# A graph network on one core: the places of eight steps loaded as sixteen 32-bit offsets

## The chip, the cores and the metric

The kernel runs on one core of a Trainium2 chip. The metric is the time of one execution on the device in microseconds (us), lower is better; the figure of a kernel is the median of several runs.

## What is computed

The reference is four layers of a graph network on 50,000 nodes with 128 features and 50,000 edges, sorted by target node. The last layer, to which this change belongs, is three hops of the same propagation:

```python
norm = dinv[src] * dinv[dst]
x = user_emb
acc = x
for _ in range(N_LAYERS):                       # 3
    x = _lgconv(x, src, dst, norm, n)           # segment_sum(x[src] * norm, dst)
    acc = acc + x
return acc / (N_LAYERS + 1)
```

The third layer ends in a sum of the same kind (`segment_sum(msg, col)`). So four times over, the rows of a table of 50,000 x 128 floats are fetched by the edges' sources and summed by the edges' targets.

## The kernel before

Nodes and edges are padded to 392 tiles of 128. A **step** is one matmul that adds one edge tile's 128 fetched rows into one node tile's 128 sums; since the edges are sorted by target, 784 steps cover all pairs that meet (392 edge tiles and 392 node tiles, walked like a merge). Which pair a step takes depends on the data, so the kernel computes it on the chip.

Early in the kernel (around 600 us, scope `mp`) VectorE works out, for each step, the edge tile's place in a ring of 32 tiles (`clamp_i & 31`) and the node tile's place in PSUM's 32 tiles (`node_i & 31`): `place_i`, copied to bytes in `place_8`, written to DRAM (`step_tab`) and read back as one row on one partition, `step_row`, 16 values for each group of eight steps. `LEAD` is 32, `TPG` 4, `IPG` 2, `GROUPS` 98, `D` 128.

Four passes use these places, from about 5100 us to the end: `p0` (end of the third layer), `p1`, `p2`, `p3` (the hops). Every pass has the same class `Merge` and runs on five engines at once, with no order among them but semaphores:

- POOL, `gathers` (line 1876): 98 groups of four indirect DMAs, each fetching 128 rows into a slot of `ring`. It may run eight groups ahead of the steps done (`steps`), a count that it reads from `ring_row` into a register (line 1869).
- ScalarE, `widen` (line 1892): for each four steps, widens a 0/1 matrix of bytes `s8` to floats in `hot`. It waits for the gathers that these steps need and for free PSUM banks; both counts are loaded from `need_row` into two registers (line 1886).
- PE, `sums`: for each group of eight steps, one load of 16 registers from `step_row` (line 1899), then eight matmuls (line 1907), each with its slot of `ring` and of `acc` addressed by two of the registers. A matmul of 32-bit floats shows as two MATMUL and two LDWEIGHTS records.
- VectorE: when the last step of a group of four node tiles is done (a count from `node_row`, one register, line 1916), it scales the sums out of PSUM, adds them to the running total and clears the bank; in `p0` it also works out the norm of the next layer.
- SP: the loads and stores of whole groups.

A pass needs 98 register loads on PE (392 in all), 784 matmuls (3136 in all) and 392 gathers. The edges are denser at low node numbers, so that the first steps of a pass use up edge tiles quickly, and the later ones node tiles.

The addresses are computed on PE's sequencer between the matmuls. In the built program the register arithmetic of one matmul is one instruction (FUSED_REGOPS in the trace), holding all of its operations, here called members.

Of the kernel before, what the change touches and what calls it, by code (L numbers as in the profile page):

```python
# [7 lines left out]
I32 = mybir.dt.int32  # L8
U8 = mybir.dt.uint8
U16 = mybir.dt.uint16  # L10
ALU = mybir.AluOpType
# [4 lines left out]
D = 128  # L16
# [3 lines left out]
TPG = 4  # L20
ROWS = TPG * P
GROUPS = 98
# [14 lines left out]
IPG = ITERS // GROUPS  # L37
LEAD = RING * TPG
KEPT = "built on the chip from counts that the shapes bound"
# [275 lines left out]
def build(nc, a, out):  # L315
    a = order_edges(nc, a)
    ctx = ExitStack()
    with ctx:
        R = Scope(nc, ctx, "r")
        dram = lambda name, shape, dt=F32: nc.dram_tensor(name, shape, dt).ap()  # L320
# [18 lines left out]
        dpad_tab = dram("dpad_tab", (TILES + 1, P), I32)  # L339
        ends_tab = dram("ends_tab", (2, TILES))  # L340
        cnt_tab = dram("cnt_tab", (NPAD,))
        step_tab = dram("step_tab", (GROUPS, IPG * 2 * TPG), U8)
        need_tab = dram("need_tab", (GROUPS, IPG * 2), U16)
        ring_tab = dram("ring_tab", (GROUPS, 1), U16)
        node_tab = dram("node_tab", (GROUPS, 1), U16)
# [6 lines left out]
        eps = R.sb("eps", [P, 1])  # L352
        src_i = R.sb("src_i", [P, TILES], I32)
        gcn_b, dinv_b, hop_b, quarter_b = (R.sb(n, [P, TILES]) for n in ("gcn_b", "dinv_b", "hop_b", "quarter_b"))
        step_row = R.sb("step_row", [1, GROUPS, 2, IPG * TPG], U8)
        need_row = R.sb("need_row", [1, ITERS, 2], U16)
        ring_row = R.sb("ring_row", [1, GROUPS], U16)
        node_row = R.sb("node_row", [1, GROUPS], U16)
# [2 lines left out]
        R = Scope(nc, early, "r")  # L361
# [90 lines left out]
        with ExitStack() as c2:  # L452
            S = Scope(nc, c2, "s")
# [51 lines left out]
            for k in range(3):  # L505
                w = a[f"L1_gnn_W_att_{k + 1}"]
# [6 lines left out]
            for b in range(TPG):  # L513
                n = min(GROUPS, full - b * GROUPS)
                o = b * GROUPS * P
# [12 lines left out]
            with nc.Block() as block:  # L528
                @block.sync
                def _(sp):  # L530
                    for dst, src in loads:
                        sp.dma_start(dst, src).then_inc(loaded, 16)
                    sp.wait_ge(filled, 3)
                    for dst, src in pads:
                        sp.dma_start(dst, src).then_inc(loaded, 16)
                    sp.wait_ge(loaded, 16 * (len(loads) + len(pads)))
# [123 lines left out]
            with ExitStack() as c3:  # L660
                N0 = Scope(nc, c3, "n0")
                x = N0.sb("x", [P, 2, TPG, D])
                h = N0.sb("h", [P, 2, TPG, D])
# [167 lines left out]
        with ExitStack() as c2:  # L831
            S = Scope(nc, c2, "mp")
# [8 lines left out]
            tile_i, clamp_i, node_i = (S.sb(n, [GROUPS, 2, TPG], I32) for n in ("tile_i", "clamp_i", "node_i"))  # L841
            need_i = S.sb("need_i", [GROUPS, 2, 2], I32)
            place_i = S.sb("place_i", [GROUPS, 2, 2, TPG], I32)
            place_8 = S.sb("place_8", [GROUPS, 2, 2, TPG], U8)
            count_i = S.sb("count_i", [GROUPS, 2, 2], I32)
            count_16 = S.sb("count_16", [GROUPS, 2, 2], U16)
            ring_16, node_16 = S.sb("ring_16", [GROUPS, 1], U16), S.sb("node_16", [GROUPS, 1], U16)
# [6 lines left out]
            loaded, chain, tabled, rooted, turned, fetched, placed, stored = (S.sem(n) for n in (  # L854
                "loaded", "chain", "tabled", "rooted", "turned", "fetched", "placed", "stored"))
            C_TILE = 4
            with nc.Block() as block:
                @block.sync
                def _(sp):
                    sp.dma_start(ends[:, :, :], ends_tab.unsqueeze(0).to_broadcast([GROUPS, 2, TILES])).then_inc(loaded, 16)  # L860
                    sp.dma_start(ring_end[:, :], ends_tab[1].rearrange("(g k) -> g k", k=TPG)).then_inc(loaded, 16)
                    sp.dma_start(cnt_t[:, :, :], cnt_tab.rearrange("(g k p) -> g k p", p=P, k=TPG)).then_inc(loaded, 16)
                    sp.wait_ge(tabled, 1)
                    sp.dma_start(step_tab, place_8[:, :, :, :].rearrange("g w h c -> g (w h c)")).then_inc(stored, 16)
                    sp.dma_start(need_tab, count_16[:, :, :].rearrange("g h w -> g (h w)")).then_inc(stored, 16)
                    sp.dma_start(ring_tab, ring_16[:, :]).then_inc(stored, 16)
                    sp.dma_start(node_tab, node_16[:, :]).then_inc(stored, 16)
                    sp.wait_ge(stored, 64)
                    sp.dma_start(step_row[:, :, :, :].rearrange("o g w c -> o (g w c)"),
                                 step_tab.rearrange("g c -> (g c)").unsqueeze(0)).then_inc(stored, 16)  # L870
                    sp.dma_start(need_row[:, :, :].rearrange("o t w -> o (t w)"),
                                 need_tab.rearrange("g c -> (g c)").unsqueeze(0)).then_inc(stored, 16)
                    sp.dma_start(ring_row[:, :], ring_tab.rearrange("g o -> o g")).then_inc(stored, 16)
                    sp.dma_start(node_row[:, :], node_tab.rearrange("g o -> o g")).then_inc(stored, 16)
                    sp.wait_ge(stored, 128)
# [16 lines left out]
                def _(v):  # L892
# [11 lines left out]
                    v.tensor_copy(node_i[:, :, :], node_f[:, :, :])  # L904
                    v.tensor_scalar(need_i[:, :, 0], tile_c[:, :, TPG - 1], float(TPG), None, ALU.add)
                    link(v.tensor_scalar(need_i[:, :, 1], node_f[:, :, TPG - 1], float(TPG), None, ALU.add))
                    v.tensor_scalar(place_i[:, 0], clamp_i[:, :, :], LEAD - 1, None, ALU.bitwise_and)
                    v.tensor_scalar(place_i[:, 1], node_i[:, :, :], LEAD - 1, None, ALU.bitwise_and)
                    link(v.tensor_scalar(count_i[:, :, :], need_i[:, :, :], 2, None, ALU.logical_shift_right))
                    v.tensor_copy(place_8[:, :, :, :], place_i[:, :, :, :])  # L910
                    v.tensor_copy(count_16[:, :, :], count_i[:, :, :])
                    link(v.tensor_scalar(ring_f[:, :], ring_end[:, TPG - 1:TPG], 1.0, None, ALU.add))
                    link(v.tensor_copy(ring_16[:, :], ring_f[:, :]))
# [51 lines left out]
        with ExitStack() as c2:  # L965
            S = Scope(nc, c2, "e0")
# [161 lines left out]
        with ExitStack() as c2:  # L1128
            S = Scope(nc, c2, "n1")
# [189 lines left out]
        with ExitStack() as c2:  # L1319
            S = Scope(nc, c2, "m1")  # L1320
# [135 lines left out]
        with ExitStack() as c2:  # L1456
            S = Scope(nc, c2, "sd")
# [8 lines left out]
            loaded, scanned, ended, turned, gated, linked, back, carried, fixed, stored = (S.sem(n) for n in (  # L1466
                "loaded", "scanned", "ended", "turned", "gated", "linked", "back", "carried", "fixed", "stored"))
# [42 lines left out]
        with ExitStack() as c2:  # L1510
            S = Scope(nc, c2, "e1")
# [130 lines left out]
        with ExitStack() as c2:  # L1642
            S = Scope(nc, c2, "n2")
# [203 lines left out]
        class Merge:  # L1847
# [36 lines left out]
            def widen(self, act, t):  # L1884

                _, needs = nc.values_load_multi_w_load_instructions(  # L1886
                    need_row[0:1, t, :], engines=[mybir.EngineType.Activation], min_val=1, max_val=GROUPS, skip_runtime_bounds_check_because=KEPT)
                if t >= TPG:
                    act.wait_ge(self.steps, TPG * (t - TPG + 1))
                act.wait_ge(self.arrived, needs[0])  # L1890
                act.wait_ge(self.free, needs[1])  # L1891
                act.copy(self.hot[:, t % TPG, :], s8[:, t, :]).then_inc(self.hot_there, 1)  # L1892

            def sums(self, pe):

                ring = self.ring[:, :].rearrange("p (i d) -> p i d", d=D)
                acc = self.acc[:, :].rearrange("p (j d) -> p j d", d=D)
                for w in range(GROUPS):
                    _, at = nc.values_load_multi_w_load_instructions(
                        step_row[0:1, w, :, :].rearrange("o a c -> o (a c)"), engines=[mybir.EngineType.PE], min_val=0,  # L1900
                        max_val=LEAD - 1, skip_runtime_bounds_check_because=KEPT)
                    for s in range(IPG * TPG):
                        k = s % TPG
                        t = w * IPG + s // TPG
                        if k == 0:
                            pe.wait_ge(self.hot_there, t + 1)
                        ins = pe.matmul(acc[:, bass.ds(at[IPG * TPG + s], 1), :].rearrange("p o d -> p (o d)"),  # L1907
                                        self.hot[:, t % TPG, k * P:(k + 1) * P],
                                        ring[:, bass.ds(at[s], 1), :].rearrange("p o d -> p (o d)"),
                                        start=False, stop=False, skip_group_check=True)  # L1910
                        if k == TPG - 1:
                            ins.then_inc(self.steps, TPG)
# [8 lines left out]
        with ExitStack() as c2:  # L1921
            S = Scope(nc, c2, "p0")
# [13 lines left out]
            x_out = [S.sem(f"x_out{i}") for i in range(HELD)]  # L1936
            s8_in = [S.sem(f"s8_in{c}") for c in range(CHUNKS)]
            blanked, opened, x3_there, sums, moments, root, scaled, centred, z0_there = (S.sem(n) for n in (
                "blanked", "opened", "x3_there", "sums", "moments", "root", "scaled", "centred", "z0_there"))
            with nc.Block() as block:  # L1940
# [29 lines left out]
                def _(v):  # L1970
# [11 lines left out]
                    def refill(g, u, r):  # L1982
                        ready(v, x3_there, g)
                        if g + BANKS < GROUPS:
                            seed(g + BANKS)
                        freed(v, moments, g)
                        for k in range(TPG):
                            ins = v.bn_stats(stats[:, u, k, :], x3[:, g % HELD, k, :])
                        ins.then_inc(sums, 1)
# [141 lines left out]
        with ExitStack() as c2:  # L2131
            S = Scope(nc, c2, "p3")
# [101 lines left out]
```

## Time and profile before

| | us |
|---|---|
| median of 3 runs | 7667.85 |
| lowest, highest | 7660.69, 7672.31 |
| the profiled execution's own time | 7669.78 |
| its span | 7668.1 |
| mean granted TensorE clock of the span | 0.805 |
| PE, VectorE, POOL, ScalarE busy in the span | 5265.4, 4753.5, 3855.7, 2625.5 |

The span is that of the program's instructions; the profiled execution's own time lies 1.7 us above it. Busy time leaves out register, branch and semaphore instructions and the issue of DMAs. A wait "<-issue" is idle time that ended without any other engine's signal in the profile: the engine's own sequencer had not handed over the next instruction. Records with a q behind the engine (PEldq, ACTq, DVEq) are the sequencer's own instructions; PE's stand under the weight load's name.

### The profile page before, as it was taken

To read this page: it belongs to the slowest core of one execution; us is meant where nothing else is said; L and a number is where in the kernel's file an instruction comes from. 1 tells how busy PE (TensorE), PEld (TensorE's weight loads), DVE (VectorE), ACT (ScalarE), POOL (GpSimd) and SP (SyncE) were. 2 spreads that over 40 slices of the span, in tenths; PEclk is the share of its full clock that TensorE was granted. 3 is DMA by queue.
4 is the path that set the end of the run, shared out by engine and by line. 5 is a ranking of instruction groups with operands and counts; after the bars stand their busy time and mean duration, and the time that the engine had idled before them with its cause. 6 is when DMAs were issued, how large, how long until landed. Compare 5 with 4: busy or idle time off the path is not lost. (4 is left out here: it accounts for less than half of the span.)

```text
span 7668.1 us, 108328 instructions
## 1 busy us (share of the span) xinstructions
PE 5265.4 (69%) x26059; PEld 3945.5 (51%) x26060; DVE 4753.5 (62%) x13559; ACT 2625.5 (34%) x5500; POOL 3855.7 (50%) x3845
## 2 busy tenths in 40 slices
PE   4655887999999997866776777755554554554555
PEld 3434665666666665544554444444544544544455
DVE  6985776666666663338998888844781342243267
ACT  3543555333333334432222555532211211221122
POOL 0004665333333326765554777667627744753773
PEclk8886888999999999988888888875665665666566
DMA  5545666444444434434455666655763664566476
GB/s 162 168 139 116 202 201 196 132 131 134 134 134 134 131 112 121 122 109 130 146 150 156 202 204 203 204 156 155 216 175 103 181 183 120 158 184 168 122 203 197
DMA packets 1206395, 1206.73 MB, mean 157 GB/s; under 512 B 227819, under 2 KB 910596, under 8 KB 1205984
## 3 DMA queue, kind: packets, MB, share of 16 engines
q1 hardware_dynamic: 846624, 493.12, 23.4%
q0 software_dynamic: 144512, 337.01, 17.1%
q10 hardware_dynamic: 215040, 374.17, 13.0%
q8 instruction: 77, 1.26, 0.1%
q14 instruction: 142, 1.16, 0.0%
HBM read 647.14 MB, written 559.12 MB: 157 GB/s over the span
## 5 line engine op out<-in xcount | busy, mean ns | idle before, releaser
L1907 PE MATMUL p_acc<-p_ring,p_hot 128*128 x6272 | 1349.1, 400 | 1209.1 <-issue 765.1
L1907 PEld LDWEIGHTS p_acc<-p_ring,p_hot 128*128 128x128 f32 x6272 | 1233.7, 300 | 1325.2 <-issue 1325.2
L1876 POOL DMA_INDIRECT p_ring<-z_tab,r_src_i x1176 | 1120.6, 953 | 813.5 <-issue 325.6
L1892 ACT CAST p_hot<-m_s 128x512 f32<-128x512 uint8 x784 | 483.8, 618 | 2074.3 <-PE p_acc L1907 1138.6
L1218 PE MATMUL n_py<-r_w_agg,n_aggt 128*128 128x384 f32 x3136 | 1076.5, 486 | 1.1 <-DVE n_x L1273 1.1
L1218 PEld LDWEIGHTS n_py<-r_w_agg,n_aggt 128*128 128x128 f32 x3136 | 566.5, 191 | 312.3 <-ACT n_aggt L1303 1.3
L2090 DVE TENSOR_TENSOR p_z<-p_acc,r_hop_b 128x512 f32<-128x512 f32 x196 | 135.6, 692 | 816.3 <-PE p_acc L1907 813.1
L1162 POOL TENSOR_TENSOR n_xc<-n_x,r_c_post 128x512 f32<-128x512 f32 x98 | 125.2, 1277 | 895.0 <-DVE n_x L1261 895.0
L425 ACT ACTIVATE n_h<-n_x,n_ln_shift,n_ln_scale 128x128 f32<-128x128 f32 x1176 | 484.0, 481 | 225.4 <-DVE n_ln_shift L418 225.4
L447 POOL DMA_INDIRECT e_rows<-m_tab,r_src_i x392 | 370.6, 945 | 356.1 <-DVE e_scaled L1559 235.0
L447 POOL DMA_INDIRECT e_rows<-b_tab,r_src_i x392 | 425.1, 1085 | 247.3 <-issue 136.6
L1364 POOL DMA_INDIRECT dn_tab<-m_dlog,r_first_i x392 | 409.8, 1045 | 178.5 <-issue 121.2
L1876 POOL DMA_INDIRECT p_ring<-t_tab,r_src_i x392 | 374.7, 956 | 211.9 <-issue 124.6
L447 POOL DMA_INDIRECT n_agg<-e_tab,r_last_i x392 | 396.4, 1011 | 140.6 <-issue 127.2
L447 POOL DMA_INDIRECT n_sums<-e_tab,r_last_i x392 | 378.0, 964 | 133.8 <-issue 92.9
L1261 DVE SCALAR_TENSOR_TENSOR n_x<-n_py,r_nsc,n_xc 128x128 f32<-128x128 f32 x392 | 110.3, 344 | 465.3 <-PE n_py L1221 465.3
L1571 DVE TENSOR_TENSOR_SCAN e_run<-r_keep,e_run,e_pt 128x512 f32<-128x512 f32 (+1 forms) x294 | 354.4, 1261 | 0.0
L1303 ACT COPY n_aggt<-n_pq 128x512 f32<-128x512 f32 x392 | 211.0, 587 | 359.4 <-PE n_pq L435 359.4
L435 PE MATMUL n_pt<-r_ident,n_h 128*128 128x128 f32 x1176 | 187.7, 284 | 180.9 <-ACT n_h L425 159.3
L435 PE MATMUL e_pt<-r_ident,e_scaled 128*128 128x128 f32 x1176 | 203.2, 303 | 144.4 <-DVE e_run L1571 125.0
L879 POOL IOTA mp_step_no<- 98x8 f32 x1 | 0.1, 138 | 573.5 <-POOLq L162 573.5
L399 DVE BATCH_NORM_STATS2 n_ln_stats<-n_x 128x6 f32<-128x128 f32 x1176 | 256.3, 281 | 39.2 <-DMA n_x<-in_x 29.8
(311 smaller groups left out, 11219.4 us busy)
## 6 DMA issues: line engine op xcount, KB each, us to landing
e_tab<-e_res ACTq DMA_DIRECT2D x98, 1024.0 KB
e_tab<-e_res ACTq DMA_DIRECT2D x98, 776.0 KB
z_tab<-p_z SPq DMA_DIRECT2D x294, 256.0 KB
h_tab<-n_h ACTq DMA_DIRECT2D x196, 256.0 KB, 3.7
n_h<-h_tab SPq DMA_DIRECT2D x196, 256.0 KB
y_tab<-p_total SPq DMA_DIRECT2D x196, 256.0 KB
p_y<-y_tab SPq DMA_DIRECT2D x196, 256.0 KB
n_x<-in_x SPq DMA_DIRECT2D x194, 256.0 KB
```

What stands on the lines that cost most here:

```text
L399: ins = v.bn_stats(self.stats[:, u, k, :], self.src(u)[:, k, :])
L425: ins = act.activation(self.dst(u)[:, k, :], self.src(u)[:, k, :], ACT.Relu, scale=self.scale[:, u, k:k + 1], bias=self.shift[:, u, k:k + 1])
L435: ins = pe.transpose(dst[:, k * P:(k + 1) * P], src[:, k, :], ident[:, :])
L447: pool.indirect_dma_start(out=dst[:, k, :], out_offset=None, in_=table[:, :], in_offset=bass.IndirectOffsetOnAxis(ap=index[:, t:t + 1], ax ...
L1218: pe.matmul(py[k][:, :], aggt[:, q, k * P:(k + 1) * P], w_agg[:, q, :, :].rearrange("p j n -> p (j n)"), start=(q == 0), stop=False, skip_ ...
L1303: act.copy(aggt[:, q, :], pq[q % 2][:, :]).then_inc(q_taken, 1)
L1364: pool.indirect_dma_start(out=dn_tab[:, :], in_=dlog[:, u, k, :], in_offset=None, out_offset=bass.IndirectOffsetOnAxis(ap=first_i[:, t:t + ...
L1571: v.tensor_tensor_scan(t[:, u, :], m[0:n], p[:, :], t[:, 1 - u, ROWS - 1:ROWS], ALU.mult, ALU.add).then_inc(scanned[j], 1)
L1876: pool.indirect_dma_start(out=self.ring[:, slot * D:(slot + 1) * D], out_offset=None, in_=self.table[:, :], in_offset=bass.IndirectOffsetO ...
L1892: act.copy(self.hot[:, t % TPG, :], s8[:, t, :]).then_inc(self.hot_there, 1)
L1907: ins = pe.matmul(acc[:, bass.ds(at[IPG * TPG + s], 1), :].rearrange("p o d -> p (o d)"), self.hot[:, t % TPG, k * P:(k + 1) * P], ring[:, ...
L2090: v.tensor_tensor(z[:, u], merge.bank_rows(g), cols(hop_b, g), ALU.mult).then_inc(z_there, 1)
```

## The change

`step_row` and `step_tab` hold 32-bit integers in place of bytes, so that the 16 values of a group of eight steps take 64 bytes in place of 16. The row starts in both kernels at byte address 25408 of the partition, a multiple of 64. VectorE shifts each place left by 7 bits (times 128) in the instruction that masks it, the copy to bytes goes, and the matmul's operands are addressed by the loaded value itself as an offset in elements, where it was a tile number that had to be multiplied by 128 first.

```diff
-        step_row = R.sb("step_row", [1, GROUPS, 2, IPG * TPG], U8)
+        step_row = R.sb("step_row", [1, GROUPS, 2, IPG * TPG], I32)
...
-            place_8 = S.sb("place_8", [GROUPS, 2, 2, TPG], U8)
...
-                    sp.dma_start(step_tab, place_8[:, :, :, :].rearrange("g w h c -> g (w h c)")).then_inc(stored, 16)
+                    sp.dma_start(step_tab, place_i[:, :, :, :].rearrange("g w h c -> g (w h c)")).then_inc(stored, 16)
...
-                    v.tensor_scalar(place_i[:, 0], clamp_i[:, :, :], LEAD - 1, None, ALU.bitwise_and)
-                    v.tensor_scalar(place_i[:, 1], node_i[:, :, :], LEAD - 1, None, ALU.bitwise_and)
+                    v.tensor_scalar(place_i[:, 0], clamp_i[:, :, :], LEAD - 1, 7, ALU.bitwise_and, ALU.logical_shift_left)
+                    v.tensor_scalar(place_i[:, 1], node_i[:, :, :], LEAD - 1, 7, ALU.bitwise_and, ALU.logical_shift_left)
...
-                    v.tensor_copy(place_8[:, :, :, :], place_i[:, :, :, :])
...
-                ring = self.ring[:, :].rearrange("p (i d) -> p i d", d=D)
-                acc = self.acc[:, :].rearrange("p (j d) -> p j d", d=D)
                 for w in range(GROUPS):
                     _, at = nc.values_load_multi_w_load_instructions(
                         step_row[0:1, w, :, :].rearrange("o a c -> o (a c)"), engines=[mybir.EngineType.PE], min_val=0,
-                        max_val=LEAD - 1, skip_runtime_bounds_check_because=KEPT)
+                        max_val=(LEAD - 1) * D, skip_runtime_bounds_check_because=KEPT)
...
-                        ins = pe.matmul(acc[:, bass.ds(at[IPG * TPG + s], 1), :].rearrange("p o d -> p (o d)"),
+                        ins = pe.matmul(self.acc[:, bass.ds(at[IPG * TPG + s], D)],
                                         self.hot[:, t % TPG, k * P:(k + 1) * P],
-                                        ring[:, bass.ds(at[s], 1), :].rearrange("p o d -> p (o d)"),
+                                        self.ring[:, bass.ds(at[s], D)],
                                         start=False, stop=False, skip_group_check=True)
```

On PE no instruction comes, goes or moves. This is its program at the start of a pass, before (ISA is the fused register instruction, `r_step_row` the row of places):

```order
L1949 MATMUL p_acc<-p_blank 128x512 x8
L1899 TENSOR_LOAD r_step_row
L1907 ISA
L1907 MATMUL p_acc<-p_ring,p_hot 128x128
L1907 ISA
L1907 MATMUL p_acc<-p_ring,p_hot 128x128
```

and after:

```order
L1945 MATMUL p_acc<-p_blank 128x512 x8
L1895 TENSOR_LOAD r_step_row
L1903 ISA
L1903 MATMUL p_acc<-p_ring,p_hot 128x128
L1903 ISA
L1903 MATMUL p_acc<-p_ring,p_hot 128x128
```

On VectorE one row goes in the scope `mp`. Before:

```order
L908 TENSOR_SCALAR mp_place_i<-mp_node_i 98x8
L909 TENSOR_SCALAR mp_count_i<-mp_need_i 98x4
L910 CAST mp_place<-mp_place_i 98x16
L911 CAST mp_count<-mp_count_i 98x4
L912 TENSOR_SCALAR mp_ring_f<-mp_ring_end 98x1
```

and after:

```order
L907 TENSOR_SCALAR mp_place_i<-mp_node_i 98x8
L908 TENSOR_SCALAR mp_count_i<-mp_need_i 98x4
L909 CAST mp_count<-mp_count_i 98x4
L910 TENSOR_SCALAR mp_ring_f<-mp_ring_end 98x1
```

The copy to bytes is gone; the rest stands as it did.

## Rows read from the trace of the kernel before

**Rows 1.** The page's group of the sums' matmuls (busy, mean ns | idle, releaser).
```profile
L1907 PE MATMUL p_acc<-p_ring,p_hot 128*128 x6272 | 1349.1, 400 | 1209.1 <-issue 765.1
```

**Rows 2.** Waits of PE, the first 195 us of the second pass.
```profile
PE p_acc L1907 <- ACT p_hot L1892: 100.3, 27, 32.7
PE p_acc L1907 <- issue: 23.9, 10, 3.1
```

**Rows 3.** Waits of PE, the remaining stretch of the second pass.
```profile
PE p_acc L1907 <- issue: 196.2, 68, 5.1
PE p_acc L1907 <- ACT p_hot L1892: 6.8, 5, 1.4
```

**Rows 4.** Timeline of PE, two groups of eight steps in that stretch.
```profile
start us, us, engine line op out<-in xcount [idle before <-releaser]
...
6007.22 3.78 PE L1907 MATMUL p_acc<-p_ring,p_hot 128*128 x16 [3.55 <-issue]
6013.22 3.78 PE L1907 MATMUL p_acc<-p_ring,p_hot 128*128 x16 [2.22 <-issue]
```

**Rows 5.** Line of the sums, one group of eight steps, PE's sequencer.
```profile
engine op xcount: duration ns min/median/max, first and last start us, forms
L1907 PEldq FUSED_REGOPS  x8: 74/74/74, 6007.1 to 6008.2; - x8
...
L1907 PE MATMUL p_acc<-p_ring,p_hot x5: 421/422/574, 6007.2 to 6008.2; 128*128 x5
```

**Rows 6.** Line of the register load, the two loads around that group.
```profile
L1899 PEldq TENSOR_LOAD <-r_step_row x2: 4713/4832/4952, 6002.1 to 6008.3; - x2
```

**Rows 7.** Line of the register load, whole span.
```profile
L1899 PEldq TENSOR_LOAD <-r_step_row x392: 3783/4364/6879, 5099.6 to 7654.8; - x196
```

**Rows 8.** Line of the register load, from 5952 us to that pass's end.
```profile
L1899 PEldq TENSOR_LOAD <-r_step_row x73: 3784/4852/5942, 5948.5 to 6396.1; - x73
```

**Rows 9.** Other register loads: POOL's, VectorE's, ScalarE's.
```profile
L1869 POOLq TENSOR_LOAD <-r_ring_row x360: 269/276/930, 5137.5 to 7592.5; - x180
...
L1916 DVEq TENSOR_LOAD <-r_node_row x392: 282/292/1122, 5122.5 to 7663.5; - x196
...
L1886 ACTq TENSOR_LOAD <-r_need_row x784: 465/472/1511, 5105.2 to 7650.4; - x196
```

**Rows 10.** Fused register operations of two and three members on PE.
```profile
L103 PEldq FUSED_REGOPS  x138: 37/43/48, 666.2 to 5044.3; - x138
...
L1207 PEldq FUSED_REGOPS  x46: 51/51/62, 1369.3 to 2791.0; - x46
```

**Rows 11.** The gathers of the second pass, first 185 us; then all of it.
```profile
L1876 POOL DMA_INDIRECT p_ring<-z_tab,r_src_i x148: 940/944/956, 5758.4 to 5941.9; - x148
...
L1876 POOL DMA_INDIRECT p_ring<-z_tab,r_src_i x392: 938/944/956, 5758.4 to 6339.4; - x196
...
  PE p_acc L1907: 102.1, 39
```

**Rows 12.** Stretches after the early part: passes one, two and four.
```profile
core 0: us, PE busy (x) PEld busy (x) DVE busy (x) ACT busy (x) POOL busy (x), PEclk, DMA share, GB/s
5285.00:5757.00 472.00, 250.27 (x1200) 231.10 (x1200) 359.39 (x1514) 91.42 (x148) 236.63 (x246) 0.64 0.69 194
5942.00:6410.00 468.00, 256.42 (x1195) 236.82 (x1194) 188.37 (x514) 91.44 (x148) 231.00 (x245) 0.64 0.65 180
7245.00:7668.00 423.00, 244.12 (x1200) 225.20 (x1200) 282.35 (x857) 91.83 (x149) 241.15 (x246) 0.67 0.72 197
```

**Rows 13.** The only 32-bit register loads: a flag, once, on VectorE.
```profile
L286 DVEq TENSOR_LOAD <-ord_flag x1: 551/551/551, 15.3 to 15.3; - x1
L286 DVEq FUSED_REGOPS  x1: 228/228/228, 15.9 to 15.9; - x1
```

**Rows 14.** VectorE where the tables are made.
```profile
606.02 0.20 DVE L910 CAST mp_place<-mp_place_i 98x16 uint8<-98x16 int32 x1
...
623.89 0.21 SPq L869 DMA_DIRECT2D r_step_row<-step_tab  x1
```

More of the change, by code:

```diff
@@ L341, in build @@
         cnt_tab = dram("cnt_tab", (NPAD,))
-        step_tab = dram("step_tab", (GROUPS, IPG * 2 * TPG), U8)
+        step_tab = dram("step_tab", (GROUPS, IPG * 2 * TPG), I32)
         need_tab = dram("need_tab", (GROUPS, IPG * 2), U16)
```

## The prediction

> **What bounds the kernel now.** The change touches only the four passes, which fill the time from 5100 us to the end. First I read the page's group of the sums' matmuls [rows 1]: its engine idles almost as long as the matmuls are busy, and most of that is "issue", not another engine. The waits of PE say where. In the first 195 us of the second pass PE waits for ScalarE's widened matrices, 100.3 us [rows 2], which themselves wait for gathers. In the rest of the pass it waits 196.2 us in 68 places for its own sequencer, and 6.8 us for ScalarE [rows 3]. So each pass has an early part that goes at the pace of the gathers, and a long part that goes at the pace of PE's sequencer.
>
> The timeline shows that second pace: a group of eight steps (16 matmul records) starts at 6007.22, the next at 6013.22, with 3.78 us of matmuls and 2.22 us of idle time in it [rows 4]. The sequencer's own rows give the reason. Its eight register instructions begin within 1.1 us, 6007.1 to 6008.2, at 74 ns each [rows 5], and the load for the next group starts at 6008.3 and takes 4.7 us [rows 6], to 6013.0. The matmuls had ended at 6011.0. A group's period is load + 1.3 us, whatever PE does. Over the span the load takes 3783 ns at least and 4364 in the median [rows 7]; in the sequencer-bound part of the second pass the median is 4852 [rows 8].
>
> How many groups are in this state: 73 loads lie in the second pass from 5952 us on [rows 8]. I count 70 of 98 in each pass, since a few of the first only catch up with the gathers, 280 in all.
>
> What comes next if the sequencer gets faster: POOL. While nothing holds it, 148 gathers start in 183.5 us, 1.248 us each; later they are spread over a longer time, as POOL waits 102.1 us for steps to be done [rows 11]. 392 at full pace are 489 us. VectorE is next in the first pass, 359.39 us busy in the 472 us after its early part [rows 12].
>
> **The change, part by part.**
>
> *The register arithmetic.* Six members in one instruction become four. The price of a member comes from other lines: PE's fused instruction takes 43 ns with two members and 51 with three [rows 10], and 74 with six [rows 5]: 7.7 to 8 ns a member. So four should take about 58.5 ns, 15.4 less. Eight a group: 0.123 us. These instructions run in series with the load, and nothing else is under them: the matmuls that they feed end 2 us before the load does. 280 groups by 0.123 us are 34 us. The bounds: nothing, if the 74 ns are not what spaces them, and two sixths of the 74 ns, 24.7 by 8 by 280 = 55 us. I take 34. In the early parts this gain is worth nothing, since the gathers cover it.
>
> *The load of 16 registers.* This is the big term: 3783 ns at least, 4.2 to 4.9 us usually, 280 times. The number of registers stays 16. 
>
> The Trainium skill, "Runtime: NRT & Kernel Launch", section "Instruction fetch mechanics", says that a register load costs about 200 ns a register even in bulk. That agrees with a walk and not with one trip for the row; as an estimate by that page, sixteen would take 3200 ns, nearer to the second case below than to the 3783 of the trace.
>
> *VectorE's copy, the shift, the tables.* The copy to bytes was 0.20 us long [rows 14] and held the chain by that at most; the shift rides in instructions that stay. The row of places grows from 1568 to 6272 bytes, in one transfer issued in 0.21 us and before three others that are waited for with it [rows 14]. Together -0.2 to +0.3 us: nothing.
>
> **The sum.** The profiled execution took 7669.78 us, its span 7668.1, 1.7 less; the median 7667.85 is 1.9 below that execution. I subtract from the median: 7667.85 - 34 = 7634 us. Its own range is 7612 to 7668. A difference under 0.2%, some 15 us, would be about what a measurement of this kernel can't tell from none.
>
> **The rivals.**
>
> *A 32-bit element is cheaper than a byte.* For it: the second 16-bit register adds 190 ns, each further byte 237, and engine differences (269 against 282 for one register [rows 9]) are too small for that. At 190 ns sixteen take 465 + 14 x 190 = 3125, 658 less; with the arithmetic 0.781 us a group, by 280 = 219. The early part then lasts a little longer, as the gathers bind for some more groups; I take 208: 7460 us. Against it: 190 comes from another engine and from two registers only. The Trainium skill's 200 ns a register, named above, would as an estimate take 583 ns off the load and give some 7470 us.
>
> *An aligned row is fetched in one trip.* Against it: the sixteen bytes also lay in one aligned stretch, and took sixteen trips' time. For it: elements of the registers' own width, which no row of PE shows. Then a group takes under 2 us of sequencer and 3.8 of matmuls, and the gathers bind. After a pass's first 148 gathers 244 remain, 305 us at 1.248, plus some 9 for the last to land and be summed and 20 to the next pass. The stretches of 468 and 423 us [rows 12] become 334: gains of 134, 134 (third pass, like the second) and 89; the first pass can't go below VectorE's 359, a gain of 113. That is 470; since the DMA share is 0.65 to 0.72 there already [rows 12] and must rise by a third or more, I take 430: 7238 us, between 7190 and 7350.
>
> *A 32-bit element is dearer.* The flag's load took 551 ns, 269 more than VectorE's shortest 16-bit load. Its neighbour, a fused instruction, took 228 ns [rows 13] though three members cost 51 on PE, so most of that is a first execution, about 177; 92 remain. If they fell on every register, a load would be 1.5 us longer: 280 x (1.5 - 0.12) = +386, 8054 us. It decides from 7.7 ns a register on, where it outweighs the arithmetic's 0.123 us. Against it: a trip is a trip, for a byte as for a word.
>
> *Nothing comes of it.* The eight register instructions start about 0.16 us apart with 74 ns in each [rows 5]; if the other half, which the matmul's two records need, also hides the arithmetic, the time stays at 7668 us. Against it: a sequencer does one thing after the other, and all of it precedes the load.
>
> **How the numbers follow.** The arithmetic alone: 0.45. Cheaper elements: 0.20. One trip: 0.21. Dearer elements: 0.07. Nothing: 0.07. The prediction is the likeliest, 7634. The range must hold 8 in 10: the first three have 0.86, so that it runs from 7200, inside the one-trip case, to 7660; the dearer case and nearly all of "nothing" lie outside. Faster by over 0.2%: 0.45 less 0.02 for an arithmetic that gives under 15 us, plus 0.20 and 0.21, is 0.84. Within: 0.09. Slower: 0.07.
>
> **What would show it.** The register instruction of the sums at about 58 ns in place of 74, and eight of them 0.12 us closer together. The load at 3783 at least if its price is by the register; 3.1 us for cheaper elements; under 1 us for one trip, and then PE's waits turn from "issue" to ScalarE and the gathers keep 1.25 us to a pass's end, where POOL's wait for PE is gone. I am wrong if the load's shortest time moves by more than 0.1 us either way, or if the passes' early parts, which end when the 148th gather has started, change length.

## The result and the profile after

The changed kernel takes 7288.07 us (median of 4 runs, 7284.30 to 7293.55) where the kernel before takes 7669.94 (4 runs). The ratio is 0.9505, with a 95% interval from 0.9488 to 0.9521: 382 us less. I had forecast 34 less.

The register load and the fused register instruction over the whole span, the load in the second pass from 5902 us on (columns: line, engine, operation, count, shortest/median/longest in ns, first and last start in us):

```profile
L1895 PEldq TENSOR_LOAD <-r_step_row x392: 1101/1202/2787, 5110.5 to 7265.9; - x196
...
L1903 PEldq FUSED_REGOPS  x3136: 55/55/71, 5121.5 to 7268.3; - x196
...
L1895 PEldq TENSOR_LOAD <-r_step_row x72: 1101/1494/2691, 5901.0 to 6212.5; - x72
```

The load of the same 16 registers fell from 3783 ns at least and 4364 in the median [rows 7] to 1101 and 1202; in the part of the second pass that was bound by it, from 4852 [rows 8] to 1494. The register instruction fell from 74 ns [rows 5] to 55.

The waits of PE in the second pass, first in its first 195 us, then in the rest:

```profile
PE p_acc L1903 <- ACT p_hot L1890: 145.6, 37, 53.3
...
PE p_acc L1903 <- ACT p_hot L1890: 95.0, 53, 6.0
PE p_acc L1903 <- issue: 17.0, 21, 1.8
```

"Issue" was 196.2 us in the rest [rows 3] and is 17.0; what PE waits for now, in the late part as in the early one, is ScalarE's widened matrices, and those wait for POOL, as ScalarE's own waits in the same rest of the pass show (for POOL's count of landed gathers, and for PSUM banks that VectorE has made ready):

```profile
ACT p_hot L1890 <- POOLq L1880: 197.3, 57, 7.5
...
ACT p_hot L1890 <- DVE p_acc L2099: 9.4, 11, 4.9
```

The gathers of that pass, and what POOL was idle for before them:

```profile
L1874 POOL DMA_INDIRECT p_ring<-z_tab,r_src_i x392: 938/944/953, 5707.9 to 6206.6; - x196
...
  POOLq L162: 96.2, 1
  DMA p_ring<-z_tab,r_src_i: 10.1, 33
  PE p_acc L1903: 1.5, 5
```

392 gathers start in 498.7 us, 1.275 us each against 1.248 in the full-pace stretch before the change, and POOL waits 1.5 us for PE, where it was 102.1 [rows 11]. (The 96.2 us behind POOLq is the one wait ahead of the pass.) So the late part of the pass, which went at the pace of PE's sequencer, now goes at that of the gathers, like the early one. The late stretches of passes one, two and four, of which rows 12 has the counterparts (columns: stretch, length, busy time of PE, its weight load, VectorE, ScalarE, POOL, granted clock as a share, DMA share, GB/s):

```profile
5892.00:6235.00 343.00, 207.34 (x1184) 187.91 (x1184) 187.35 (x508) 90.98 (x148) 230.63 (x245) 0.76 0.87 245
5295.00:5707.00 412.00, 224.91 (x1192) 204.54 (x1192) 359.92 (x1514) 91.36 (x149) 236.22 (x247) 0.72 0.77 222
6942.00:7292.00 350.00, 216.45 (x1192) 197.22 (x1192) 276.28 (x847) 90.57 (x149) 243.36 (x246) 0.74 0.83 237
```

They went from 472, 468 and 423 us [rows 12] to 412, 343 and 350. The DMA share rose to 0.77 to 0.87 and did not stop it. The granted clock rose too, from 0.64 to 0.76 in the second pass; it did not set the time, since before the change a group's matmuls ended 2 us before the load behind them [rows 4, rows 6].

In the first pass VectorE, 359.92 us busy in the 412, takes over towards the end. From 5500 to 5707 us ScalarE waits mostly for the banks that VectorE makes ready:

```profile
ACT p_hot L1890 <- DVE p_acc L1969: 93.4, 30, 6.6
ACT p_hot L1890 <- POOLq L1880: 19.3, 7, 3.7
```

Where the 376 us between the two spans (7668.1 and 7291.8) lie is told by the first and last load of each pass, passes one to four, here after the change and then before it:

```profile
L1895 PEldq TENSOR_LOAD <-r_step_row x98: 1101/1135/2012, 5110.5 to 5657.1; - x98
...
L1895 PEldq TENSOR_LOAD <-r_step_row x98: 1101/1326/2691, 5707.4 to 6212.5; - x98
...
L1895 PEldq TENSOR_LOAD <-r_step_row x98: 1101/1435/2787, 6235.1 to 6736.9; - x98
...
L1895 PEldq TENSOR_LOAD <-r_step_row x98: 1101/1109/1617, 6757.1 to 7265.9; - x98
```

```profile
L1899 PEldq TENSOR_LOAD <-r_step_row x98: 3784/4328/6879, 5099.6 to 5724.4; - x98
...
L1899 PEldq TENSOR_LOAD <-r_step_row x98: 3784/4838/5942, 5757.8 to 6396.1; - x98
...
L1899 PEldq TENSOR_LOAD <-r_step_row x98: 3783/4830/5908, 6410.1 to 7046.3; - x98
...
L1899 PEldq TENSOR_LOAD <-r_step_row x98: 3784/4264/4601, 7060.4 to 7654.8; - x98
```

From a pass's first load to its last: 624.8, 638.3, 636.2 and 594.4 us before, 546.6, 505.1, 501.8 and 508.8 after; 431 us less. Of these, 44 come back in the stretches from a pass's last load to the next pass or the end, which were 33, 14, 14 and 13 us and are 50, 23, 20 and 26: PE is done earlier there than what comes after it. The remaining 11 are lost before the passes, where the first load starts at 5110.5 in place of 5099.6. In the other kernels below this start lies between 5094.5 and 5112.3 without relation to the edit, so I give it no cause.

### The profile page after: what moved, and what is told of

Same layout as the page of the kernel before. It is cut to its first block and busy times, and to the rows that moved or that the text cites. A ratio compares the mean times of both kernels' runs of the same rounds, so it can differ in the third digit from the quotient of the medians.

```text
span 7291.8 us, 108328 instructions
## 1 busy us (share of the span) xinstructions
PE 5111.8 (70%) x26060; PEld 3791.5 (52%) x26060; DVE 4752.9 (65%) x13558; ACT 2623.8 (36%) x5500; POOL 3862.2 (53%) x3845
## 5 line engine op out<-in xcount | busy, mean ns | idle before, releaser
L1903 PE MATMUL p_acc<-p_ring,p_hot 128*128 x6272 | 1207.0, 365 | 950.1 <-ACT p_hot L1890 882.9
L1903 PEld LDWEIGHTS p_acc<-p_ring,p_hot 128*128 128x128 f32 x6272 | 1089.7, 267 | 1068.0 <-issue 1066.4
```

The source lines that it names most:

```text
L1903: ins = pe.matmul(self.acc[:, bass.ds(at[IPG * TPG + s], D)], self.hot[:, t % TPG, k * P:(k + 1) * P], self.ring[:, bass.ds(at[s], D)], st ...
```

## The experiments

Two questions were open: what made the load cheap, and why 3 us less in 392 loads gave 380 us and no more. The theories on record are "one trip for an aligned row", "price by the width of an element", and for the second question "the gathers bind now" against "PE's sequencer still binds".

**The load alone.** 32-bit tile numbers, addresses computed as before the change.

```diff
-v.tensor_scalar(place_i[:, 0], clamp_i[:, :, :], LEAD - 1, 7, ALU.bitwise_and, ALU.logical_shift_left)
+v.tensor_scalar(place_i[:, 0], clamp_i[:, :, :], LEAD - 1, None, ALU.bitwise_and)
...
-ins = pe.matmul(self.acc[:, bass.ds(at[IPG * TPG + s], D)],
+ins = pe.matmul(acc[:, bass.ds(at[IPG * TPG + s], 1), :].rearrange("p o d -> p (o d)"),
```

> The load's part of the change alone: step_row holds 32-bit tile numbers, the matmul's addresses are computed with six members as before the change. What the load fell to (1101 ns at least, 1202 in the median, in the changed kernel) comes from the 32-bit row, by every theory, so the load stays at about 1.1 us and the fused register instruction returns to 74 ns. If the gathers bind the passes now, the 0.12 us a group are hidden and the time is that of the changed kernel, 7288 us, within 10 us. If PE's sequencer still binds a good part of the groups, some 100 to 200 groups pay 0.12 us: 7300 to 7312 us.

7287.11 us (4 runs, 7285.49 to 7287.62), ratio to the kernel before 0.9504 (0.9488 to 0.9520): the whole gain without the arithmetic. The load and the register instruction in this kernel:

```profile
L1897 PEldq TENSOR_LOAD <-r_step_row x392: 1101/1275/2966, 5112.3 to 7259.5; - x196
...
L1905 PEldq FUSED_REGOPS  x3136: 74/74/94, 5122.8 to 7261.8; - x196
```

Both are as expected. The shorter arithmetic, 19 ns an instruction, is worth nothing that these runs can tell once the gathers set the pace.

**The arithmetic alone, with 16-bit elements.**

```diff
-step_row = R.sb("step_row", [1, GROUPS, 2, IPG * TPG], I32)
+step_row = R.sb("step_row", [1, GROUPS, 2, IPG * TPG], U16)
...
+v.tensor_copy(place_16[:, :, :, :], place_i[:, :, :, :])
```

> The arithmetic alone, as near as it goes: offsets times 128 in 16-bit elements, 32 bytes a row, four members. My price of the arithmetic was 15.4 ns an instruction, 34 us in the whole kernel, if the load stays as long as that of bytes. Theory 'one trip for an aligned row of 32-bit elements': 16-bit elements go one by one, 3.1 to 3.8 us a load, the kernel at 7460 (if a 16-bit element is cheaper than a byte, 190 ns) to 7634 us. Theory 'price by bytes moved or by width': a 16-bit load lies between the two, some 2 us, and the kernel near 7340 us.

7646.60 us (10 runs, 7632.72 to 7658.52), 18 less than the kernel before in the same comparison (7664.59, 19 runs), ratio 0.9973 (0.9961 to 0.9984), which is 12 to 30 us. The load over the whole span, the register instruction, and the load in the second pass from 5957 us on:

```profile
L1897 PEldq TENSOR_LOAD <-r_step_row x392: 3783/4468/6779, 5110.4 to 7638.1; - x196
...
L1905 PEldq FUSED_REGOPS  x3136: 55/55/76, 5121.7 to 7643.6; - x196
...
L1897 PEldq TENSOR_LOAD <-r_step_row x73: 3783/4915/6207, 5953.4 to 6392.5; - x73
```

The time is 13 us above the 7634 of the expectation. A 16-bit element costs what a byte does, 3783 ns for sixteen, so "price by width" is wrong and my rival "a 32-bit element is cheaper than a byte" with it, as far as it rested on 16-bit elements. The arithmetic gained 19 ns an instruction, more than my 15.4, which is 43 us for 280 groups; but the load behind it got longer in the median, 4915 ns for 4852 [rows 8], and 280 times 0.06 gives 18 us back. What is left, 25, agrees with the measured 18 within its interval. In the late part of all four passes the load's median is longer than before the change, by 33 to 124 ns; why, no run here shows.

**The row moved by 4 bytes.**

```diff
-step_row = R.sb("step_row", [1, GROUPS, 2, IPG * TPG], I32)
+step_room = R.sb("step_row", [1, 1 + GROUPS * 2 * IPG * TPG], I32)
+step_row = step_room[:, 1:1 + GROUPS * 2 * IPG * TPG].rearrange("o (g w c) -> o g w c", w=2, c=IPG * TPG)
```

> The changed kernel with the row of places moved by one element, so that each group's 64 bytes begin 4 bytes past a multiple of 64. Theory 'aligned row': the one trip needs the alignment; the load goes back to walking by the register, 3 to 3.8 us, and the kernel to 7460 to 7634 us; or it takes two trips, some 1.4 us, and the kernel stays within 20 us of 7288. Theory 'width alone': the load stays at 1.10 us at least and the time at 7288 us.

7643.56 us (10 runs, 7637.93 to 7666.55), ratio 0.9969 (0.9958 to 0.9980): all of the load's gain is gone, and what the arithmetic alone gives is left (21 us; the expected range ended at 7634 because it had 34 us for it). The load:

```profile
L1896 PEldq TENSOR_LOAD <-r_step_row x392: 3797/4468/7252, 5094.5 to 7628.0; - x196
```

The element is the same 32 bits; only its place differs. So the width alone is not enough and the place counts; the next run says which alignment it is.

**A block of loads by themselves.** The changed kernel with 19 kinds of register loads on PE, six of each, added between the tables and the first edge pass. Three of its lines:

```python
use(load(p32[0:1, i * 32 + 0:i * 32 + 16], **how)[1])  # p32 from 0, 16
use(load(p32[0:1, i * 32 + 1:i * 32 + 17], **how)[1])  # p32 from 1, 16
use(load(p32[0:1, i * 32 + 0:i * 32 + 15], **how)[1])  # p32 from 0, 15
```

> The changed kernel with a block of register loads on PE added between the making of the tables and the first edge pass, six times each of: 32-bit elements (16, 8, 4, 2, 1, 15 from an aligned row; 16 from 1, 4 and 8 elements past it; 8 from 8 and from 12 past it), 16-bit (16, 8, 2, 1) and bytes (16, 8, 4, 1). Theory 'one trip for an aligned row': sixteen aligned 32-bit elements at 1.1 us, eight or fifteen of them either likewise cheap (a row's read plus some 55 ns a register) or walked at 200 ns each; those past the row dearer; 16-bit and bytes near 190 to 237 ns an element. Theory 'width': each 32-bit element costs some 55 to 70 ns wherever it lies, 16-bit ones twice and bytes four times that. The block adds about 0.2 to 0.3 ms.

One execution, 7460.86 us; its time says nothing, its rows do. First the 32-bit elements from an aligned row, 16, 8, 4, 2, 1 and 15 of them (lines 983 to 988):

```profile
L983 PEldq TENSOR_LOAD <-pb_p x6: 1105/1109/1296, 638.7 to 782.2; - x6
...
L984 PEldq TENSOR_LOAD <-pb_p x6: 592/592/598, 640.1 to 783.5; - x6
...
L985 PEldq TENSOR_LOAD <-pb_p x6: 329/330/338, 640.9 to 784.3; - x6
...
L986 PEldq TENSOR_LOAD <-pb_p x6: 547/547/548, 641.6 to 784.8; - x6
...
L987 PEldq TENSOR_LOAD <-pb_p x6: 303/307/308, 642.3 to 785.5; - x6
...
L988 PEldq TENSOR_LOAD <-pb_p x6: 1577/1582/1589, 642.8 to 786.0; - x6
```

Four elements take 330 ns, each further four some 260 more; two take 547, more than four do, and fifteen 1582, more than sixteen. One element alone costs 307, hardly less than four together. So the load goes by fours, each four about as long as one element by itself, and a rest is taken one by one: fifteen are three fours and three singles. Then sixteen from element 1, 4 and 8, and eight from element 12 (lines 989, 990, 991, 993):

```profile
L989 PEldq TENSOR_LOAD <-pb_p x6: 3802/3805/3805, 644.5 to 787.7; - x6
...
L990 PEldq TENSOR_LOAD <-pb_p x6: 1104/1107/1107, 648.5 to 791.7; - x6
...
L991 PEldq TENSOR_LOAD <-pb_p x6: 1102/1103/1103, 649.8 to 793.0; - x6
...
L993 PEldq TENSOR_LOAD <-pb_p x6: 587/587/590, 651.9 to 795.0; - x6
```

From element 1 all sixteen go one by one, 3805 ns, although three aligned fours lie inside; from 4 and 8, and for eight across the border of 64 bytes, nothing is lost. The condition, in these rows, is 16 bytes at the start and not 64. Last, 16 and 2 elements of 16 bits and 16 and 8 bytes (lines 994, 996, 998, 999):

```profile
L994 PEldq TENSOR_LOAD <-pb_p x6: 3790/3790/3801, 652.7 to 795.8; - x6
...
L996 PEldq TENSOR_LOAD <-pb_p x6: 517/519/520, 658.8 to 801.9; - x6
...
L998 PEldq TENSOR_LOAD <-pb_p x6: 3793/3796/3808, 659.9 to 803.1; - x6
...
L999 PEldq TENSOR_LOAD <-pb_p x6: 1927/1927/1927, 663.9 to 807.0; - x6
```

Narrow elements go one by one even where sixteen of them lie in one aligned 16-byte stretch. Neither theory on record was right as it stood: the unit is an aligned group of four 32-bit elements.

**The row moved by 16 bytes**, the same edit with 4 in place of 1.

> The changed kernel with the row moved by four elements, 16 bytes: each group's 64 bytes then cross a multiple of 64. From the probe (16 elements from element 4 took 1104 ns, from element 0 1105, from element 1 3802) the load works by aligned 16-byte quarters and not by rows of 64: load 1.10 us at least, time 7288 us within 10. If the row of 64 counts in the passes: over 7400 us.

7285.72 us (4 runs, 7282.73 to 7291.47), ratio 0.9502 (0.9486 to 0.9518), the changed kernel's. The load:

```profile
L1896 PEldq TENSOR_LOAD <-r_step_row x392: 1102/1372/2910, 5109.1 to 7255.7; - x196
```

In the passes too the alignment to 64 bytes does nothing.

**The row loaded twice, and three times.**

```diff
-_, at = nc.values_load_multi_w_load_instructions(...)
+loads = [nc.values_load_multi_w_load_instructions(...)[1] for _ in range(2)]
+at = [loads[i % 2][i] for i in range(2 * IPG * TPG)]
```

> The changed kernel with each group's row loaded twice in a row (half of the registers used from each). PE's sequencer gets 1.1 us more at least, some 1.4 us in the late parts of a pass, at all 392 groups. Theory 'the gathers bind the passes now': a walk through the groups with the gathers at 4.99 us per four tiles hides most of it: +80 us at most, 7290 to 7370. Theory 'PE's sequencer still binds': 280 groups by 1.4 us, +390, some 7680 us.

> The same with three loads, so that the sequencer has 3.3 us at least and some 4.3 in the late parts, about what the byte row took. Theory 'only the sequencer's length counts, by the gathers' slack': the slack is used up and the time is near the kernel's before the change, 7600 to 7690 us. If loads of aligned rows are cheap because they wait less on the matmuls or the DMAs, and not because they are short, the three stay under it: 7400 to 7500 us.

Twice: 7313.36 us (7290.34 to 7320.23), ratio 0.9527 (0.9509 to 0.9545), in the range of "the gathers bind". Three times: 7471.76 (7461.49 to 7488.04), ratio 0.9751 (0.9735 to 0.9767), in the range that I had given to loads that are cheap because they wait less. PE's waits at the sums, over the whole span, with one load (the changed kernel), two and three:

```profile
PE p_acc L1903 <- ACT p_hot L1890: 882.9, 374, 53.3
...
PE p_acc L1903 <- issue: 65.2, 85, 2.2
...
PE p_acc L1904 <- ACT p_hot L1890: 633.8, 257, 52.8
PE p_acc L1904 <- issue: 322.4, 205, 4.4
...
PE p_acc L1904 <- ACT p_hot L1890: 629.3, 268, 33.6
PE p_acc L1904 <- issue: 451.1, 180, 4.5
```

The first 1.1 us or more that is added to each of 392 groups costs 25 us: "issue" grows by 257 us, and the wait for ScalarE shrinks by 249. The second costs 158, and the wait for ScalarE hardly shrinks any more. From the first gather of the second pass to its last it is 498.7 us with one load, 493.0 with two, 525.3 with three, and was 581.0 before the change. That is the bend where the gathers stop covering the sequencer. From the other side it is the answer to the second question: of the three microseconds that the change took off each group, only the first part could shorten the passes.

The three loads came out 128 us below the 7600 at which the range of "only the sequencer's length counts" began. The load with two and with three (from 5902 us, second pass):

```profile
L1895 PEldq TENSOR_LOAD <-r_step_row x144: 1099/1424/3215, 5901.8 to 6234.7; - x144
...
L1895 PEldq TENSOR_LOAD <-r_step_row x222: 1099/1202/2446, 5900.7 to 6292.9; - x111
```

The medians of a single load are 1494, 1424 and 1202 ns with one, two and three of them a group. But the three of a group differ, and together they take 4.04 us in the median, from the first one's start to the last one's end. So 4.3 was only a little too high; the error was to call it about what the byte row took, which was 4.85 in that part. Load plus 1.3 us [rows 6] gives 5.34 us a group, and the groups there start 5.31 us apart in the median: the sequencer's length again sets the pace.

Since the time fell into the other theory's range, the traces have to divide the two. A load under which no packet of the hardware DMA queues (the loads and stores of whole groups) was in flight took 3784 to 3803 ns before the change (42 loads) and 1101 to 1114 after it (77 loads). So 2.7 us are the load's own length. In the late part of the second pass the median lies 1.07 us above the shortest load before and 0.39 after, so that another 0.7 us there is a smaller addition, whatever makes it. Both theories had a part; the length is the larger one.

**Half of each gather's rows.** Leaves out half of the edges in all four passes: each gather fetches 64 rows, the ring's other half is zero.

```diff
+pool.memset(self.ring[P // 2:P, :], 0.0).then_inc(self.blank, 1)
...
-pool.indirect_dma_start(out=self.ring[:, slot * D:(slot + 1) * D], out_offset=None,
+pool.indirect_dma_start(out=self.ring[0:P // 2, slot * D:(slot + 1) * D], out_offset=None,
...
-in_offset=bass.IndirectOffsetOnAxis(ap=src_i[:, t:t + 1], axis=0))
+in_offset=bass.IndirectOffsetOnAxis(ap=src_i[0:P // 2, t:t + 1], axis=0))
```

> The changed kernel with each gather fetching 64 rows in place of 128 (the sums leave out half of the edges; the other half of the ring is zero, set once a pass). Theory 'the gathers bind the passes': a gather takes clearly less than 0.94 us on POOL, and each pass gets shorter, the second and third from 505 us to some 400, where PE's matmuls (3.8 us a group, 98 groups, 372 us) bind next; the first stays at 359 us of VectorE or more: 7288 - 350 to - 150. If PE or VectorE binds already, the passes keep 500 us and the kernel 7288 less 30 at most.

7247.90 us (4 runs, 7237.38 to 7266.76), ratio 0.9459 (0.9440 to 0.9479): between the two ranges on record. POOL's gathers in the second to fourth pass:

```profile
L1876 POOL DMA_INDIRECT p_ring<-z_tab,r_src_i x1176: 903/909/1425, 5690.4 to 7202.3; - x196
...
  DMA p_ring<-z_tab,r_src_i: 40.5, 133
```

A miss in size: half the rows take 909 ns of POOL in place of 944, not half, so the experiment moved the suspected bound by little. It moved the time by the same little: 35 ns by 1568 gathers are 55 us, and from first gather to last the four passes are 55 us shorter together (1940.9 for 1995.7). The kernel is 40 shorter than the changed one; the four added memsets on POOL take 3.5 us each. That fits passes paced by POOL's issue of gathers, and speaks against the bytes they move, of which 51 MB less were moved in the whole kernel. What would bind the passes below that I could not see.

## Why the prediction was wrong, step by step

- **What bounded the kernel.** Right. The period of a group was load plus 1.3 us, and when the load shrank the "issue" waits went with it. Of the two signs of being wrong, the load's shortest time moved by 2.7 us; the early parts kept their length (183.5 us for the first 148 gathers of the second pass, before and after).
- **What comes next.** Right: the gathers, and in the first pass VectorE, but there only from about 5500 us on.
- **The register arithmetic.** 15.4 ns forecast, 19 measured: three members cost 51 ns [rows 10], four 55 and six 74, so a member has no even price, as the sum assumed. The two that went are multiplications by 128; whether that is why, no run tells. In the kernel before it would be worth 18 us by itself (12 to 30) where I had 34, because the load took part of it back. In the changed kernel it is worth nothing that can be told, since the gathers cover it.
- **The load of 16 registers.** This is the step that failed. I priced its change at 0, where the whole change gave 382 us, because "sixteen neighbours in one 16-byte stretch are not fetched together". The observation was true and stays true of bytes and 16-bit elements; the inference to 32-bit ones was not. No row of PE showed a 32-bit load, and the price was taken from narrow ones as if the number of registers alone counted. Measured: 237 ns a register for narrow or unaligned elements, 69 for sixteen in aligned fours (1105 / 16).
- **The rivals.** The one that came nearest was "an aligned row is fetched in one trip", 7238 us at a chance of 0.21. It was wrong on the unit, four groups of four elements and not the whole row, 1.1 us and not 0.28, and right on what follows, since the gathers cover either. Its stretches of 334 us, passes two and four, came out at 343 and 350. The first pass, which it put at no less than VectorE's 359, came out at 412: VectorE still waited 35.6 us for PE's sums in the first half of that stretch (5295 to 5500 us), so its work did not fill it. "Cheaper elements", which I had from the 190 ns of ScalarE's second register, is refuted by PE's own 16-bit loads; two of them take 519 ns on PE, 465 on ScalarE, so engines differ by more than I allowed. "Dearer elements" rested on the flag that VectorE loads [rows 13]; POOL loads the same 32-bit flag too, in 507 ns, so it was not the only one. On PE one 32-bit element took 307 ns and one byte or 16-bit element 292.
- **The 200 ns a register** of the Trainium skill ("Runtime: NRT & Kernel Launch", "Instruction fetch mechanics"), which I had as speaking for a walk: here it is near the one-by-one loads (237 ns) and far from the aligned fours of 32 bits (69 ns). In its section "Terms" the page describes that load as one from HBM, and the row here lies in SBUF; I had carried the figure over.
- **Tables and VectorE's copy.** Forecast as nothing, and nothing can be told: the variation before the passes is larger.

Left open: why a load takes longer in the passes than alone (1494 ns against 1105, 4852 against 3796). It isn't the number of rows gathered: with half of them the load is at 1101 ns at least and 1202 in the median, as in the changed kernel. The traces narrow it down. The loads with no packet of the hardware DMA queues under them took their shortest time (3784 to 3803 ns before, 1101 to 1114 after), although nearly all had gathers in flight; where eight or more such packets were in flight in the mean, the median is 4786 ns before (142 loads) and 1431 after (262). So the longer loads go together with the loads and stores of whole groups. That these cause it is not shown, as no run takes them out. And whether the fours are a matter of the sequencer's program or of its memory port: no run here tells.

## What to carry to other kernels

A register load is a serial piece of the sequencer's time; compare its period with what the engine waits for before pricing it. If several values are needed, store them as 32-bit elements, four to an aligned 16 bytes, and a multiple of four: loading one value more can be quicker than loading one less (sixteen 1105 ns, fifteen 1577). This was measured on PE alone. And a price read off one kind of operand holds for that kind; where the new kind has no row, the far rival deserves more than the row seems to allow.

## What the runs showed of the hardware

- Register loads on PE: one 32-bit element 307 ns, two 547, four 330, eight 592, fifteen 1582, sixteen 1109, from an aligned row (sixteen also from 16 and 32 bytes past its start, 1107 and 1103); sixteen from 4 bytes past it 3805. Narrow elements: two of 16 bits 519, eight 1927, sixteen 3790 to 3796.
- The load of sixteen bytes took 3784 to 3803 ns where no packet of the hardware DMA queues was in flight, and 4786 in the median where eight or more were. That the packets cause it is not shown.
- The width of the data moved doesn't decide: sixteen bytes in one 16-byte stretch take 3.4 times as long as sixteen 32-bit values in 64 bytes.
- A gather of 64 rows holds POOL for 909 ns and one of 128 rows for 944: almost all of its cost is per instruction.
- The fused register instruction with four members took 55 ns on PE, with six 74.
